# Feed-forward rows prepared two batches ahead, and the first product moved among the last attention work

## The chip, the core and the metric

The kernel runs on one core of one Trainium2 chip. The metric is the device time of one execution in microseconds (us), the median of the runs shown. The core's engines are TensorE (PE, with its weight loads shown as PEld), VectorE (DVE), ScalarE (ACT), GpSimd (POOL) and SyncE (SP), which here only issues DMAs. Each engine runs its own instruction list in order and waits on semaphores for the others.

## What is computed

A transformer layer with adaptive layer norms on x of 16 batches x 256 tokens x 256 channels, in float32. Cut to what matters:

```python
mod = (_silu(L0_c) @ L0_wmod).reshape(L0_c.shape[0], 6, 1, -1)
sa, ca, ga, sb, cb, gb = (mod[:, 0], mod[:, 1], mod[:, 2], mod[:, 3], mod[:, 4], mod[:, 5])
h = _layernorm(x, axis=-1) * (1 + ca) + sa
x = x + ga * _L0_attn_ref(h, ...)            # 16 heads, causal softmax, latent keys and values
h = _layernorm(x, axis=-1) * (1 + cb) + sb   # the feed-forward rows
x = x + gb * _L0_ffn_ref(h, ...)
# _L0_ffn_ref, all 256 tokens are selected:
scores = jnp.einsum('bsd,d->bs', hidden_states, router_weight) + router_bias[0]
weights = jax.nn.sigmoid(top_scores)
h = jax.nn.gelu(jnp.einsum('bkd,df->bkf', selected, w1) + b1)      # 256 -> 1024
processed = jnp.einsum('bkf,fd->bkd', h, w2) + b2                  # 1024 -> 256
weighted = processed * weights[:, :, None]
out = flat.at[flat_idx].add(weighted.reshape(b * K, d))
```

## The kernel before

The program has four stages that all engines pass together: weights and modulation rows, projections of all batches, attention, feed-forward. Between stages `leave` and `enter` make each engine wait until all others have left. A batch is two tiles (t) of 128 tokens. Precise matmuls are made of three passes (`three`, L409 to L414): each operand is split into a rounded high part and a low remainder, made by ACT (a Copy) and DVE (a subtraction).

**Attention** goes batch by batch over 8 pairs of heads (p); a pair's scores on PE (L568) are masked on DVE, exponentiated on ACT, normalised on POOL (L1410), turned on PE two pairs later (L579) and weighed with the latent rows once per four pairs (`weigh`, L594); `round_o` on ACT (L1216) and `split_o` on DVE (L908) split the result for `project` on PE (L412 to L414). POOL also finishes the rotary part of the queries (L1395 to L1400) and adds the gated result into x (`add_out`, L1435). In the last batch the feed-forward is prepared: `variance(0)` and `normed2(0)` on DVE in pair 6 with `rstd(0)` on POOL between them, w1 and w2 rounded whole on ACT (L1247, pairs 6 and 7), the low part of w1 on DVE in pair 7 (L946) ahead of `invert` of that pair. After the attention POOL makes the rows of batch 0 (`modulate`, L1422 and L1428).

**Feed-forward**, per batch b: `up` on PE is 48 matmuls in 4 quarters g (bank g), which ACT turns into `act_hi` and `act_full` with four Gelu instructions a quarter (L1283) and DVE into `act_lo` (`split_act`, L1025). `down` on PE is 48 matmuls in 4 quarters, each waiting for its `act_lo`; between quarters 1 and 2 stands `turn_h(b+1)`, four transposes (L658) of the next batch's rows, which ACT rounds (`round_h`, L1272) and DVE splits (`split_h`, L1020) for the next `up`. `mix` on DVE (L1033 to L1039) takes the result of `down`, weights it with the router's sigmoid and adds the rows; `finish` on POOL gates it (L1471) and adds x (L1474), and SP stores it.

The order is written out by hand. DVE's list for batch b: mix(b-1), variance(b+1), act_lo 0, normed2(b+1), act_lo 1, 2, 3, score(b+1) (L1013), split_h(b+1). ACT's: Gelus of b, router(b+1) (L1291, which waits for score), round_h(b+1). POOL's: rstd(b+1) (L1415), modulate(b+1), finish(b-1). The rows `h2` have two slots, so the second half of `modulate` (the shift) waits until `mix` has read the slot.

Of the kernel before, what the change touches and what calls it, by code (L numbers as in the profile page):

```python
# [26 lines left out]
F32 = mybir.dt.float32  # L27
F32R = mybir.dt.float32r
# [22 lines left out]
def adaln_layer(nc, x, wq_a, q_norm_w, wq_b, wkv_a, kv_norm_w, wkv_b, wo, router_w, router_b,  # L51
# [3 lines left out]
    with ExitStack() as ctx:  # L55
# [54 lines left out]
        qn_t1 = sb("qn_t1", [P, B * S], F32, a_ctx)  # L110
# [11 lines left out]
        c_nat = sb("c_nat", [B, 4, D], F32, s_ctx)  # L122
# [40 lines left out]
        gate_a = sb("gate_a", [P, D], F32, a_ctx)  # L163
# [12 lines left out]
        gated = sb("gated", [P, NT * D], F32, a_ctx)  # L176
# [140 lines left out]
        def _(sp):  # L317
# [49 lines left out]

            def load_h(b, slot):
                sp.dma_start(mod_h[:, slot, :], mod_rows[bass.ds(b, 1), D:3 * D].broadcast_to([P, 2 * D])).then_inc(ld_modh[slot], 16)

            def load_g(b, slot):
                sp.dma_start(mod_g[:, slot, :], mod_rows[bass.ds(b, 1), 3 * D:4 * D].broadcast_to([P, D])).then_inc(ld_modg[slot], 16)
# [14 lines left out]
            for slot in range(2):  # L387
                load_h(slot, slot)
                load_g(slot, slot)
# [16 lines left out]
        def _(pe):  # L406
# [229 lines left out]

            queries(0, 0)
# [14 lines left out]
            enter(pe, "tensor", 3)  # L652

            def turn_h(b, slot):
                pe.wait_ge(f_h2, b + 1)
                for k in range(KD):
                    for t in range(NT):
                        last = nc.tensor.transpose(bank[6][:, k * S + t * P:k * S + t * P + P],  # L658
                                                   h2[:, slot, t * D + k * P:t * D + k * P + P], ident[:, :])
                last.then_inc(f_ht, 1)  # L660

            def up(b, first=False):
                pe.wait_ge(f_hsplit, b + 1)
                for g in range(NF // 2):
                    if not first:
                        pe.wait_ge(f_act, (b - 1) * (NF // 2) + g + 1)
                    for j in range(2):
                        f = 2 * g + j
                        for k in range(KD):
                            w = slice(k * DFF + f * P, k * DFF + f * P + P)  # L670
                            last = three(bank[g][:, j * S:j * S + S], (w1_hi[:, w], w1_lo[:, w]),
                                         (h2_hi[:, k * S:k * S + S], h2_lo[:, k * S:k * S + S]), k == 0, k == KD - 1)
                    last.then_inc(f_up, 1)
# [30 lines left out]
        def _(dve):  # L704
# [221 lines left out]
            def attention(b, first=False, last=False):  # L926
                for p in range(NP):
# [602 lines left out]
```

## Time and profile before

| what | us |
|---|---|
| median of 3 runs (lowest to highest) | 972.91 (970.94 to 974.54) |
| the profiled execution, device time | 972.74 |
| its span in the trace | 970.8 |
| busy in the span: PE | 898.6 (93%) |
| busy: POOL, ACT, DVE | 684.7, 626.3, 624.9 |

The span is what the trace covers; the device time of that execution is 1.94 us longer. Busy shares are averages over four stages with different limits. The last of them, from some 756 us on, is the feed-forward.

### The profile page before, as it was taken

The page shows a single profiled execution, that of the slowest core. Times are in us where ns is not written, and L with a number is a line of the kernel's source. Part 1 is how long each engine was busy: PE and PEld are TensorE (multiplying, and loading weights), DVE is VectorE, ACT ScalarE, POOL GpSimd, SP SyncE. Part 2 cuts the span into 40 slices and gives each one's busy share as a digit, 9 for nine tenths or more (in the row PEclk, how much of TensorE's full clock was granted, in tenths as well). Part 3 has the DMA queues.
Part 4 walks back from the last instruction along what each step waited for, and adds up shares of the span by engine and source line. Part 5 has one row for each costly group of instructions (what it writes and reads, how often), then busy time and mean ns, then how long its engine had stood idle before and what let it go on. Part 6 is the DMA issues. An engine that isn't in the chain of part 4 may idle for free.

```text
span 970.8 us, 24242 instructions
## 1 busy us (share of the span) xinstructions
PE 898.6 (93%) x6920; PEld 801.9 (83%) x6920; DVE 624.9 (64%) x2746; ACT 626.3 (65%) x2103; POOL 684.7 (71%) x896
## 2 busy tenths in 40 slices
PE   4887969999999999999999999999996888889996
PEld 1555647899899899999999989989985888889996
DVE  2268645676676666766766766766765666667673
ACT  1326756777777777877877777777764544555552
POOL 2016548888888888888888888888884366666564
PEclk9559989999999999999999999999999899999998
DMA  9900000000000000000000000000003011111111
GB/s 278 240 0 2 0 6 2 1 8 0 5 5 0 5 5 0 5 5 0 5 5 0 5 5 0 5 5 0 5 21 117 12 55 47 39 49 54 54 44 39
DMA packets 23534, 27.61 MB, mean 28 GB/s; under 512 B 2016, under 2 KB 20528, under 8 KB 23248
## 3 DMA queue, kind: packets, MB, share of 16 engines
q1 hardware_dynamic: 22656, 26.68, 9.2%
q10 hardware_dynamic: 816, 0.54, 0.2%
q0 software_dynamic: 32, 0.03, 0.1%
q8 instruction: 13, 0.21, 0.1%
q14 instruction: 17, 0.14, 0.0%
HBM read 22.99 MB, written 4.26 MB: 28 GB/s over the span
## 4 chain that ended last, share of the span: by engine, by line
PE 69%; POOL 12%; issue 8%; DVE 6%; SPq 2%; ACT 1%; DMA 1%; POOLq 0%; DVEq 0%; ACTq 0%
PE bank L568 17%; PE bank L594 9%; PE bank L579 8%; PE bank L414 5%; PE bank L412 5%; PE bank L413 5%; PE bank L547 3%; PE bank L548 3%; PE bank L553 3%; PE bank L554 3%; PE bank L549 3%; POOL h_m L1422 3%; POOL f_rstd L1415 2%; PE bank L498 1%; POOL h L1428 1%
## 5 line engine op out<-in xcount | busy, mean ns | idle before, releaser
L1410 POOL TENSOR_TENSOR probs<-probs,row_inv 128x256 f32<-128x256 f32 (+1 forms) x256 | 209.4, 839 | 43.1 <-DVE row_inv L904 35.5
L1194 ACT ACTIVATE probs<-scored,row_min 128x128 f32<-128x128 f32 (+1 forms) x512 | 226.6, 446 | 2.2 <-DVE row_min L878 1.1
L876 DVE CUSTOM_DVE_ANT_0 scored<-bank,mask_pad 128x128 f32<-128x128 f32 x256 | 73.3, 286 | 119.6 <-issue 108.4
L1204 ACT ACTIVATE pt<-bank 128x384 f32<-128x384 f32 x128 | 63.0, 493 | 120.6 <-PE bank L579 120.6
L568 PE MATMUL bank<-key_t,query 128*128 (+2 forms) x512 | 109.3, 336 | 1.0 <-POOL query L1400 1.0
L1398 POOL TENSOR_TENSOR query<-pe_rot,pe_cos 64x256 f32<-64x256 f32 x128 | 93.0, 727 | 24.2 <-ACT query L1184 18.9
L1395 POOL TENSOR_TENSOR pe_rot<-pe_rot,rope 128x256 f32<-128x256 f32 x128 | 96.1, 751 | 18.2 <-DVE pe_rot L889 14.0
L579 PE MATMUL bank<-ident,probs 128*128 128x128 f32 x768 | 106.0, 275 | 1.6 <-POOL probs L1410 1.1
L878 DVE CUSTOM_DVE_ANT_0 scored<-bank,mask_pad 128x256 f32<-128x256 f32 x256 | 107.5, 420 | 0.0
L579 PEld LDWEIGHTS bank<-ident,probs 128*128 128x128 f32 x768 | 91.0, 141 | 17.1 <-POOL probs L1410 6.1
L568 PE MATMUL bank<-key_sw,query 128*128 (+2 forms) x512 | 105.0, 328 | 0.0
L1400 POOL TENSOR_TENSOR query<-pe_rot,pe_cos 64x256 f32<-64x256 f32 x128 | 93.9, 734 | 10.0
L1194 ACT ACTIVATION_READ_ACCUMULATOR probs<-scored,row_min 128x1 f32 x512 | 97.4, 190 | 0.0
L1283 ACT ACTIVATE act_hi<-bank,b_col 128x256 fp32r<-128x256 f32 x128 | 66.8, 522 | 43.5 <-PE bank L414 43.5
L594 PE MATMUL bank<-pt,lat_now 128*64 128x256 f32 (+1 forms) x1024 | 90.3, 329 | 0.0
L888 DVE TENSOR_TENSOR pe_cos<-bank,rope 128x256 f32<-128x256 f32 x128 | 54.4, 425 | 53.4 <-PE bank L554 49.9
L547 PE MATMUL bank<-q_hi,wq_hi 128*128 128x256 f32 x256 | 83.3, 325 | 4.4 <-ACT q_hi L1166 2.3
L568 PEld LDWEIGHTS bank<-key_sw,query 128*128 128x128 f32 x512 | 77.7, 192 | 6.7
L594 PEld LDWEIGHTS bank<-pt,lat_now 128*64 128x64 f32 x1024 | 64.1, 137 | 22.8 <-issue 0.2
L412 PE MATMUL bank<-wout_hi,o_hi 128*128 128x256 f32 x256 | 72.9, 285 | 6.1 <-DVE o_lo L908 6.1
L568 PEld LDWEIGHTS bank<-key_t,query 128*128 128x128 f32 x512 | 69.2, 193 | 7.4 <-issue 5.3
L414 PE MATMUL bank<-wout_lo,o_hi 128*128 128x256 f32 x256 | 73.4, 287 | 0.0
(169 smaller groups left out, 2756.5 us busy)
## 6 DMA issues: line engine op xcount, KB each, us to landing
x_sb<-in_L_attn_hidden_states SPq DMA_DIRECT2D x4, 1024.0 KB, 12.5
mod_h<-mod_rows SPq DMA_DIRECT2D x16, 256.0 KB, 3.5
out_x<-f_out SPq DMA_DIRECT2D x16, 256.0 KB, 2.2
key_t<-in_L_attn_wo SPq DMA_DIRECT2D x1, 2048.0 KB, 17.6
gate_a<-mod_rows SPq DMA_DIRECT2D x16, 128.0 KB, 2.9
qn_t<-in_L_ffn_w SPq DMA_DIRECT2D x2, 1024.0 KB, 6.8
mod_g<-mod_rows SPq DMA_DIRECT2D x16, 128.0 KB, 2.9
qn_t<-in_L_wmod SPq DMA_DIRECT2D x1, 1536.0 KB, 9.6
```

Of the source, the lines that this page charges most:

```text
L412: mm(out_ap, lh, rh, start=start, stop=False, **kw)
L414: return mm(out_ap, lh, rl, start=False, stop=stop, **kw)
L547: mm(dst[tile], wq_hi0[:, w[tile]], q_hi0[:, :], start=(tile == 0), stop=False, skip_group_check=True)
L568: last = mm(bank[1 + j][:, q0:q0 + n], query[:, p % 2, j * S + q0:j * S + q0 + P], key, start=(q0 == 0), stop=True, skip_group_check=True)
L579: last = nc.tensor.transpose(bank[3 + j][:, n * P:n * P + P], probs[:, p % 2, j, n * P:n * P + P], ident[:, :])
L594: last = mm(bank[5 + i // 2][64 * j:64 * j + 64, (i % 2) * S + S - n:(i % 2) * S + S], lat_now[:, k * KL:k * KL + KL], pt[:, i, j, c0:c0 + ...
L878: v.tensor_tensor_reduce(out=o[:, P:SCORE], in0=s[:, P:SCORE], in1=mask_pad[:, :], scale=-SCALE, scalar=3.0e38, op0=ALU.add, op1=ALU.min, ...
L1194: last = a(probs[:, p % 2, j, c], scored[:, p % 2, j, c], ACT.Exp, scale=-1.0, bias=row_min[:, p % 2, n:n + 1], accum_out=row_sum[:, p % 2 ...
L1395: g.tensor_tensor(pe_rot[:, p % 2, :], pe_rot[:, p % 2, :], rope[:, S:2 * S], ALU.mult).then_inc(pool_step, 1)
L1398: g.tensor_tensor(query[0:64, p % 2, S:2 * S], pe_rot[0:64, p % 2, :], pe_cos[0:64, p % 2, :], ALU.add).then_inc(pool_step, 1)
L1400: g.tensor_tensor(query[64:128, p % 2, 0:S], pe_rot[64:128, p % 2, :], pe_cos[64:128, p % 2, :], ALU.add).then_inc(a_query, 1)
L1410: last = g.tensor_tensor(part, part, inv[:, :, t:t + 1].broadcast_to([P, 2, n]), ALU.mult)
```

## The change

Five things are done.

1. In the feed-forward, the statistics and the normalising of the rows run two batches ahead rather than one. `modulate` is divided into `scale_rows` and `shift_rows`. DVE's list for batch b is now mix(b-1), act_lo 0, variance(b+2), act_lo 1, normed2(b+2), act_lo 2, 3, split_h(b+1), score(b+1). POOL's is shift_rows(b+1), finish(b-1), rstd(b+2), scale_rows(b+2).
2. ACT rounds the next rows (`round_h`) ahead of `router`, and DVE splits them ahead of `score`.
3. The rows of batch 0 are made during the last attention batch: variance in pair 0, rstd in pair 1, normed2 and scale_rows in pair 2, shift_rows in pair 4; the statistics of batch 1 in pairs 5 to 7.
4. w1 and w2 are rounded and split in eight pieces of 128x512; the first product of batch 0 (`up_part`) is done in four quarters between the last `turn_probs`, `weigh` and `project` of the attention. The Gelu table is loaded by a one-column instruction (`warm`) after the last `round_o`. `down(0)`, the Gelus of batch 0 and its act_lo no longer stand behind the stage boundary; the last `gate` and `add_out` come after them.
5. Memory is laid out anew for this (act_hi, act_lo, act_full and w2_lo share addresses with tiles that are free by then), and SP loads the first rows mod_h and mod_g at the start of the attention.

Core of the diff:

```diff
@@ SP
             enter(sp, "sync", 2)
+            for slot in range(2):
+                load_h(slot, slot)
+                load_g(slot, slot)
...
@@ PE
             attention(B - 1, last=True)
+            turn_h(0, 0)
             turn_probs(B - 1, NP - 2)
             project(B - 1, NG - 2, 1, (1,))
+            up_first(0)
             turn_probs(B - 1, NP - 1)
+            up_first(1)
             weigh(B - 1, NG - 1)
-            for half in range(2):
-                project(B - 1, NG - 1, half, (0, 1))
+            up_first(2)
+            project(B - 1, NG - 1, 0, (0, 1))
+            up_first(3)
+            project(B - 1, NG - 1, 1, (0, 1))
             leave(pe, "tensor")
...
-            turn_h(0, 0)
-            pe.wait_ge(f_w, 1)
-            up(0, True)
-            pe.wait_ge(f_w, 2)
             down(0, 0, first=True)
@@ DVE, last attention batch
-                    if last and p == NP - 2:
+                    if last and p == 0:
                         variance(0)
+                    if last and p == 2:
                         normed2(0, True)
+                    if last and p == 5:
+                        variance(1)
                     if last and p == NP - 1:
-                        dve.wait_ge(f_hi_w, 1)
-                        v.tensor_tensor(w1_lo[:, :], w1_nat, w1_hi[:, :].bitcast(F32), ALU.subtract).then_inc(f_w, 1)
+                        normed2(1)
+                        low_w(0)
+                        low_w(1)
...
             invert(B - 1, NP - 1)
+            split_h(0)
+            low_w(2)
+            low_w(3)
             keep_pt(B - 1, NP - 2)
             keep_pt(B - 1, NP - 1)
+            for n in range(4):
+                low_w(4 + n)
             for half in range(2):
                 split_o(B - 1, NG - 1, half)
-            for t in range(NT):
-                gate(B - 1, t)
             leave(dve, "vector")
@@ DVE, feed-forward
+            def products(b):
+                split_act(b, 0)
+                if not last_batches(b, 2):
+                    variance(b + 2)
+                split_act(b, 1)
+                if not last_batches(b, 2):
+                    normed2(b + 2)
+                split_act(b, 2)
+                split_act(b, 3)
+                if not last_batches(b, 1):
+                    split_h(b + 1)
+            def feed(b, slot, last=False):
+                mix(b - 1, 1 - slot)
+                products(b)
+                if not last:
+                    score(b + 1, 1 - slot)
...
+            dve.wait_ge(f_w, NF)
+            products(0)
+            for t in range(NT):
+                gate(B - 1, t)
+            enter(dve, "vector", 3)
...
             score(0, 0)
+            score(1, 1)
             feed(1, 1)
@@ ACT
                     if last and p >= NP - 2:
-                        act.wait_ge(ld_ffn[w], 16)
-                        a(hi[:, :], nat, ACT.Copy).then_inc(f_hi_w, 1)
+                        act.wait_ge(ld_ffn[0], 16)
+                        for n in range(2):
+                            high_w(2 * (p - NP + 2) + n)
...
+            round_h(0, True)
             keep_pt(B - 1, NP - 2)
             keep_pt(B - 1, NP - 1)
+            for n in range(4):
+                high_w(4 + n)
             for half in range(2):
                 round_o(B - 1, NG - 1, half)
+            a(warm[:, :], half_neg[:, 0:1], ACT.Gelu_apprx_tanh)
             leave(act, "scalar")
...
+            gelus(0, True)
+            round_h(1)
+            enter(act, "scalar", 3)
             router(0, 0)
             router(1, 1)
                     gelus(2 * i + 1 + slot)
+                    round_h(2 * i + 2 + slot)
                     router(2 * i + 2 + slot, slot)
-                    round_h(2 * i + 2 + slot)
@@ POOL, last attention batch
-                    if last and p == NP - 2:
+                    if last and p == 1:
                         rstd(0)
+                    if last and p == 2:
+                        scale_rows(0, 0, 1)
+                    if last and p == 4:
+                        shift_rows(0, 0)
+                    if last and p == 6:
+                        rstd(1)
@@ POOL, feed-forward
-            def feed(i, slot, last=False):
-                b = 2 * i + slot
-                if not last:
-                    rstd(b + 2)
-                    modulate(b + 2, slot, i + 2)
-                finish(b, slot, i)
+            def two_steps(i):
+                shift_rows(2 * i + 2, 0)
+                finish(2 * i, 0, i)
+                ahead(2 * i + 3, 1, i + 2)      # rstd, scale_rows
+                shift_rows(2 * i + 3, 1)
+                finish(2 * i + 1, 1, i)
+                if not isinstance(i, int) or i < B // 2 - 2:
+                    ahead(2 * i + 4, 0, i + 3)
...
+            scale_rows(1, 1, 1)
+            shift_rows(1, 1)
+            ahead(2, 0, 2)
+            add_out(B - 1)
+            enter(pool, "gpsimd", 3)
```

How this stands in the engines' lists, at two places. First POOL in one turn of the feed-forward (the copy ahead of the loop); before:

```order
L1415 TENSOR_TENSOR f_rstd<-f_var,half_neg 128x2
L1422 TENSOR_TENSOR h_m<-h_n,mod_h 128x256 x2
L1428 TENSOR_TENSOR h<-h_m,mod_h 128x256 x2
L1471 TENSOR_TENSOR f_gate<-f_mix,mod_g 128x256 x2
L1474 TENSOR_TENSOR f_out<-f_gate,x_sb 128x512
```

And POOL after, from the same place (L1475 is rstd, L1482 scale_rows, L1491 shift_rows, L1535 and L1538 finish):

```order
L1491 TENSOR_TENSOR h<-h_m,mod_h 128x256 x2
L1535 TENSOR_TENSOR f_gate<-f_mix,mod_g 128x256 x2
L1538 TENSOR_TENSOR f_out<-f_gate,x_sb 128x512
L1475 TENSOR_TENSOR f_rstd<-f_var,half_neg 128x2
L1482 TENSOR_TENSOR h_m<-h_n,mod_h 128x256 x2
```

The reciprocal deviations `f_rstd` stood first in a batch's list, ahead of `f_gate` and `f_out`, and stand behind them now. The other place is DVE's list of batch 1 of the feed-forward; before, from mix on (f_bn to f_var are variance, f_shift and h_n normed2):

```order
L1033 TENSOR_TENSOR f_sum<-bank,b_row 128x256 x2
L1035 TENSOR_SCALAR rout_w<-rout_t 128x2
L1039 SCALAR_TENSOR_TENSOR f_mix<-f_sum,rout_w,h 128x256 x2
L963 BN_STATS f_bn<-x_sb 128x6 x2
L718 MEMSET spare 128x1
L967 BN_AGGR f_stat<-f_bn 128x2 x2
L969 TENSOR_SCALAR f_var<-f_stat 128x2
L1025 TENSOR_TENSOR act_lo<-act_full,act_hi 128x512
L974 SCALAR_TENSOR_TENSOR f_shift<-f_stat,f_rstd 128x2
L980 TENSOR_SCALAR h_n<-x_sb,f_rstd,f_shift 128x256 x2
L1025 TENSOR_TENSOR act_lo<-act_full,act_hi 128x512 x3
```

And DVE after, from act_lo 0 of the batch on, behind the same mix:

```order
L1027 TENSOR_TENSOR act_lo<-act_full,act_hi 128x512
L988 BN_STATS f_bn<-x_sb 128x6 x2
L737 MEMSET spare 128x1
L992 BN_AGGR f_stat<-f_bn 128x2 x2
L994 TENSOR_SCALAR f_var<-f_stat 128x2
L1027 TENSOR_TENSOR act_lo<-act_full,act_hi 128x512
L999 SCALAR_TENSOR_TENSOR f_shift<-f_stat,f_rstd 128x2
L1005 TENSOR_SCALAR h_n<-x_sb,f_rstd,f_shift 128x256 x2
L1027 TENSOR_TENSOR act_lo<-act_full,act_hi 128x512 x2
L1022 TENSOR_TENSOR h_lo<-bank,h_hi 128x512
```

normed2 (f_shift, h_n) has moved from behind the first act_lo to behind the second, so that two act_lo and h_lo stand behind it, and h_lo now stands ahead of the score.

## Rows read from the trace of the kernel before

**Rows 1.** PE's timeline in the feed-forward: start, length, engine, line, instruction, [idle before, releaser]
```profile
806.10 0.66 PE L658 MATMUL bank<-ident,h 128*128 128x128 f32 x4 [1.24 <-POOL h L1428]
806.51 0.36 PE L412 MATMUL bank<-wq_hl,act_hi 128*128 128x256 f32 x1
...
819.12 0.66 PE L658 MATMUL bank<-ident,h 128*128 128x128 f32 x4 [1.23 <-POOL h L1428]
```
**Rows 2.** A stretch of the last attention batch: length, busy PE to POOL, PEclk, DMA
```profile
699.34:727.65 28.31, 28.31 (x240) 25.64 (x239) 17.66 (x95) 19.94 (x74) 24.86 (x33) 1.00 0.06 13
```
**Rows 3.** PE's timeline from the last scores to the first feed-forward product
```profile
736.74 0.45 PE L412 MATMUL bank<-wout_hi,o_hi 128*128 128x256 f32 x1 [2.40 <-DVE o_lo L908]
...
746.83 0.38 PE L412 MATMUL bank<-wout_hi,o_hi 128*128 128x256 f32 x1 [1.42 <-DVE o_lo L908]
...
750.00 0.38 PE L412 MATMUL bank<-wout_hi,o_hi 128*128 128x256 f32 x1 [1.47 <-DVE o_lo L908]
...
754.15 1.09 PE L658 MATMUL bank<-ident,h 128*128 128x128 f32 x4 [2.45 <-issue]
756.82 0.55 PE L412 MATMUL bank<-h_hi,wq_hi 128*128 128x256 f32 x1 [1.58 <-DVE h_lo L1020]
```
**Rows 4.** PE in stretches of the same place: length, busy, granted clock, DMA
```profile
736.70:740.40 3.70, 3.66 (x18) 0.54 0.00 0
756.80:760.60 3.80, 3.78 (x18) 0.50 0.00 0
```
**Rows 5.** DVE and ACT timelines between attention and the end of `down(0)`
```profile
737.07 2.88 DVE L946 TENSOR_TENSOR wq_lo<-qn_t,wq_hi 128x2048 fp32r<-128x2048 f32 x1
745.45 0.60 ACT L1216 ACTIVATE o_hi<-bank 128x512 fp32r<-128x512 f32 x1 [2.27 <-PE bank L594]
757.73 1.28 ACT L1283 ACT_TABLE_LOAD   x1
759.76 0.47 ACT L1283 ACTIVATE act_hi<-bank,b_col 128x256 fp32r<-128x256 f32 x1 [0.76 <-PE bank L414]
761.37 0.69 DVE L1025 TENSOR_TENSOR act_lo<-act_full,act_hi 128x512 fp32r<-128x512 f32 x1 [0.63 <-ACT act_full L1283]
770.56 0.76 DVE L1033 TENSOR_TENSOR f_sum<-bank,b_row 128x256 f32<-128x256 f32 x2 [0.92 <-PE bank L414]
```
**Rows 6.** POOL's timeline in the last attention batch
```profile
711.76 1.61 POOL L1410 TENSOR_TENSOR probs<-probs,row_inv 128x256 f32<-128x256 f32 x2 [1.12 <-DVE row_inv L904]
```
**Rows 7.** DVE's timeline in a batch of the feed-forward
```profile
809.73 0.76 DVE L1033 TENSOR_TENSOR f_sum<-bank,b_row 128x256 f32<-128x256 f32 x2 [0.81 <-PE bank L414]
810.60 0.88 DVE L1039 SCALAR_TENSOR_TENSOR f_mix<-f_sum,rout_w,h 128x256 f32<-128x256 f32 x2
812.61 0.69 DVE L1025 TENSOR_TENSOR act_lo<-act_full,act_hi 128x512 fp32r<-128x512 f32 x1
814.83 1.83 DVE L1025 TENSOR_TENSOR act_lo<-act_full,act_hi 128x512 fp32r<-128x512 f32 x2
```
**Rows 8.** POOL's timeline in the same batch
```profile
812.72 1.16 POOL L1415 TENSOR_TENSOR f_rstd<-f_var,half_neg 128x2 f32<-128x2 f32 x1 [3.25 <-DVE f_var L969]
815.06 2.20 POOL L1422 TENSOR_TENSOR h_m<-h_n,mod_h 128x256 f32<-128x256 f32 x2 [1.19 <-DVE h_n L980]
817.41 1.65 POOL L1428 TENSOR_TENSOR h<-h_m,mod_h 128x256 f32<-128x256 f32 x2 [0.16 <-POOL h_m L1422]
819.15 1.86 POOL L1471 TENSOR_TENSOR f_gate<-f_mix,mod_g 128x256 f32<-128x256 f32 x2
821.20 1.29 POOL L1474 TENSOR_TENSOR f_out<-f_gate,x_sb 128x512 f32<-128x512 f32 x1 [0.19 <-POOL f_gate L1471]
```
**Rows 9.** POOL's timeline elsewhere: the same instructions while DVE does other work or none
```profile
733.22 0.71 POOL L1415 TENSOR_TENSOR f_rstd<-f_var,half_neg 128x2 f32<-128x2 f32 x1 [0.17 <-DVE f_var L969]
743.18 1.42 POOL L1428 TENSOR_TENSOR h<-h_m,mod_h 128x256 f32<-128x256 f32 x2
954.23 1.43 POOL L1471 TENSOR_TENSOR f_gate<-f_mix,mod_g 128x256 f32<-128x256 f32 x2 [2.01 <-DVE f_mix L1039]
```

More of the change, by code:

```diff
@@ L635, in attention, with turn_h, up_part, up_first @@
                         project(*group(b, p, 8), 1, (1,))
+            def turn_h(b, slot):
+                pe.wait_ge(f_h2, b + 1)
+                for k in range(KD):
+                    for t in range(NT):
+                        last = nc.tensor.transpose(bank[0 if isinstance(b, int) and b == 0 else 6][:, k * S + t * P:k * S + t * P + P],
+                                                   h2[:, slot, t * D + k * P:t * D + k * P + P], ident[:, :])
+                last.then_inc(f_ht, 1)
+            def up_part(b, g):
+                for j in range(2):
+                    f = 2 * g + j
+                    for k in range(KD):
+                        w = slice(k * DFF + f * P, k * DFF + f * P + P)
+                        last = three(bank[g][:, j * S:j * S + S], (w1_hi[:, w], w1_lo[:, w]),
+                                     (h2_hi[:, k * S:k * S + S], h2_lo[:, k * S:k * S + S]), k == 0, k == KD - 1)
+                last.then_inc(f_up, 1)
+            def up_first(g):
+                pe.wait_ge(f_hsplit, 1)
+                pe.wait_ge(f_w, g + 1)
+                up_part(0, g)
             queries(0, 0)
@@ L688, in down, with up @@
                 done.then_inc(f_down, 1)
-            turn_h(0, 0)
-            pe.wait_ge(f_w, 1)
-            up(0, True)
-            pe.wait_ge(f_w, 2)
+            def up(b):
+                pe.wait_ge(f_hsplit, b + 1)
+                for g in range(NF // 2):
+                    pe.wait_ge(f_act, (b - 1) * (NF // 2) + g + 1)
+                    up_part(b, g)
             down(0, 0, first=True)
@@ L961, in variance @@
             def variance(b):
+                if isinstance(b, int) and b == B - 1:
+                    dve.wait_ge(gated_free, B + 1)
                 for t in range(NT):
@@ L1475, in finish, with ahead @@
                 pool.wait_ge(f_done, b + 1)
-            def feed(i, slot, last=False):
-                b = 2 * i + slot
-                if not last:
-                    rstd(b + 2)
-                    modulate(b + 2, slot, i + 2)
-                finish(b, slot, i)
-            rstd(1)
-            modulate(1, 1, 1)
-            feed(0, 0)
-            feed(0, 1)
-            with pool.Fori(1, B // 2 - 1) as i:
-                feed(i, 0)
-                feed(i, 1)
-            feed(B // 2 - 1, 0, last=True)
-            feed(B // 2 - 1, 1, last=True)
+            def ahead(b, slot, nth):
+                rstd(b)
+                scale_rows(b, slot, nth)
+            def two_steps(i):
[11 more added lines that the diff above has]
+            enter(pool, "gpsimd", 3)
+            two_steps(0)
+            with pool.Fori(1, B // 2 - 2) as i:
+                two_steps(i)
+            two_steps(B // 2 - 2)
+            finish(B - 2, 0, B // 2 - 1)
+            finish(B - 1, 1, B // 2 - 1)
 INS = ['L0_attn_hidden_states', 'L0_attn_wq_a', 'L0_attn_q_norm_w', 'L0_attn_wq_b', 'L0_attn_wkv_a', 'L0_attn_kv_norm_w',
```

137 lines of the change are left out of this document (63 added, 74 removed).

## The prediction, made before the changed kernel was run

> **What bounds the kernel now.** I read three views. First, PE's timeline in the feed-forward. Its period is 819.12 - 806.10 = 13.02 us a batch, and in each the transposes `turn_h` wait for POOL's last instruction of the rows [rows 1]. PE is otherwise without gaps there; the transposes start 1.24 us after the last matmul's modelled end, and since a matmul is shown as 0.28 us long while the next starts 0.12 us after it, what a wait costs is about 0.15 more, 1.39 us. So a feed-forward batch is 11.63 us of PE work and 1.39 us of waiting. Second, the same timeline where attention ends: before `project` PE waits 2.40, 1.42 and 1.47 us, before `turn_h(0)` 2.45 (the stage boundary behind `add_out`), before `up(0)` 1.58 [rows 3]; and twice the granted clock is near half, that is the 1.2 GHz level, for some 3.7 us: after the 2.40 and after the 2.45 with the 1.58 [rows 4]. `down(0)` ends at 770.45, just before the f_sum that waits for it [rows 5]. Third, the last attention batch: PE is busy all of 28.31 us, POOL 24.86 [rows 2], so POOL has little room for new work there.
>
> **The transition.** The chain before runs: `weigh` ends at 746.83 - 1.42 = 745.41 [rows 3]; o_hi, o_lo, `project`, o_hi, o_lo, `project`, gate, add_out, boundary, `turn_h(0)`, round, split, `up(0)` with half its matmuls at the low clock, `down(0)`. The sizes of its parts: from quarter 2 of `down` to the next f_sum are 809.73 - 806.51 = 3.22 us [rows 1, 7]; less some 0.35 of the last matmul's tail and DVE's wake, 24 matmuls of `down` take 2.87; the transposes take 806.51 - 806.10 = 0.41; so `up` takes 11.63 - 5.74 - 0.41 = 5.48 and a quarter of it 1.37. After, `up(0)` lies in four quarters among the waits, and `down(0)` hangs on ACT instead: weigh, o_hi, o_lo, `project` 0, o_hi, Gelu table, Gelu, act_lo 0.
>
> When does `weigh` end? (a) New on POOL in the last batch: rstd 0.71, scale_rows and shift_rows 1.42 each, by the rows without a neighbour on DVE [rows 9]: 3.55 us. POOL's idle time there is 28.31 - 24.86 = 3.45 us [rows 2], of which only five spells over 0.1 us, the longest of 1.12 [rows 6], sum to 2.18; the rest are gaps between instructions. So +1.4 us (0 to 3.6). (b) The 2.40 us wait [rows 3] comes from variance, rstd, normed2 and a whole w1 rounding in pair 6; these leave it: -1.3 (0 to -2.4). (c) w_lo of 2.88 us [rows 5] ahead of `invert` becomes normed2(1) and two pieces: -0.5. (d) `up_first(1)` ahead of `weigh`: +1.37. Sum +1.0: `weigh` ends at 746.4.
>
> From there: o_hi and o_lo 1.42 [rows 3], which hides `up_first(2)`, to 747.85; `project` of 12 matmuls 1.43 and its tail 0.17, to 749.45; o_hi 0.60 to 750.05; table load 1.28 [rows 5] and a one-column Gelu, some 0.2, to 751.55; from the first Gelu to the end of act_lo 0 761.37 + 0.69 - 759.76 = 2.30 [rows 5], to 753.85; 0.13 to PE. `down(0)` starts at 753.98. `up_first(3)` and the second `project` end some 1.5 us before that. Up to its f_sum, `down(0)` takes 2.87 + 0.41 + 3.22 = 6.5; variance(2) stands before act_lo 1, +0.4. f_sum(0) could start at 760.9 against 770.56 [rows 5]: **-9.7 us**. DVE however first does two gate and four score instructions of 128x256 (by two f_sum in 0.76 [rows 7], 2.3 us), partly while it would wait: **+1.0** (0 to 2.3). The six other weight pieces cost nothing while `weigh` and `project` keep PE; uncovered, a piece costs a quarter of 2.88, 0.72. The mod loads on SP stand ahead of a gate_a that is wanted a batch later.
>
> **The loop.** The wait of 1.39 at `turn_h` goes: shift_rows needs only mix(b-1), and the rows are there 3 us before PE wants them. What is late next? normed2(b+2) waits for rstd(b+2), which POOL now does behind shift_rows(b+1) and finish(b-1), and both begin with mix(b-1). Queued behind normed2 on DVE are act_lo 2 and 3, for which PE waits in quarters 2 and 3 of `down(b)`, which ends the batch. So a ring is closed, from f_sum to f_sum:
> - mix, 811.48 - 809.73 = 1.75 [rows 7], and 0.09 to POOL;
> - shift_rows 1.65 (1.42 to 1.65) [rows 8, 9], gap 0.09;
> - f_gate 1.75 (1.43 to 1.86) [rows 8, 9], gap 0.19;
> - f_out 1.29 [rows 8], gap 0.19;
> - rstd 0.71 (to 1.16) [rows 8, 9]; the low end, since DVE is then waiting for it;
> - from rstd's end to act_lo's start 814.83 - 813.88 = 0.95 [rows 7, 8];
> - act_lo 2, 0.92, half of the 1.83 of two beside h_m (0.69 alone) [rows 7], 0.13 to PE;
> - quarters 2 and 3 to the next f_sum, 3.22 as above.
>
> Sum **12.93 us** against 13.02: PE still waits, 1.3 us, at another place. The bounds are 12.15 with every low end and 13.7 with every high one. The ring holds for 13 batches (normed2(b+2) exists up to b = 13): 13 x -0.09 = **-1.2 us** (-11.3 to +8.8). Before, 14 batches waited; the fourteenth no longer does: **-1.4**. ACT's and DVE's swap of router, score and the splits takes nothing off this ring: h_lo is ready 2 us before `up`.
>
> POOL and DVE do slow each other. In [rows 7, 8] two act_lo and two h_m begun at 814.83 and 815.06 end at 816.66 and 817.26: 2.43 us where alone they take 1.3 and 1.4 one after the other. That is nearly a queue, not a share. The Trainium skill (SBUF — State Buffer, Who interferes with whom) says so outright: a VectorE instruction with two SBUF inputs and a GpSimd one that reads SBUF exclude each other for a whole instruction, and the one that comes first wins. By that rule act_lo 0 would stand between shift_rows and f_gate, and act_lo 1 between f_gate and f_out, and the ring would be about 13.1 rather than 12.93, the time 2.3 us more than below; the trace agrees with the rule here.
>
> **Sum.** Against the profiled execution of 972.74 (span 970.8 and 1.94 around it): -9.7 + 1.0 - 1.2 - 1.4 = -11.3, so 961.4; the median of the runs lies 0.17 higher, so **961.5 us** (rounded).
>
> **Rivals.**
> - *The loop gets its whole wait back* (the change does all it says): period 11.63, 13 x 1.3 = 17 us less, 944.6. It needs finish to be off the path, and POOL's list says it is not. 6 in 100.
> - *The transition gives half*: POOL's and DVE's new work in the last batch delays pairs by its full 3.6 us plus DVE's 2 us, or ACT reaches the Gelus late because eight pieces of rounding stand in its list. +4 to +6 us: 966.5. For it: POOL's 24.86 of 28.31. Against: the pairs with `weigh` leave gaps. 14 in 100.
> - *The clock falls in the new waits*: PE waits 1 to 2 us five times in the transition; two spells like [rows 4] cost 18 matmuls x 0.1 us each, +3.6: 965. Against: full clock after waits of 1.42 and 1.47 [rows 3]. 10 in 100.
> - *Slower*: the ring is longer than before because all of POOL's part of it runs beside DVE. The gain outside the ring is 10.1 us over 13 batches, so it turns at 13.02 + 0.78 = 13.8; all high ends give 13.7, with a further blocked act_lo 14.2, and then 978. Against: DVE has nothing to do while f_out and rstd run. 5 in 100.
> - *The change does not move the time* (within 0.5%): this needs two of the rivals above together. Included there.
>
> **How the numbers follow.** My forecast has 65 in 100; its own range is the ring at 12.6 to 13.25 (-4 to +4) with the transition's 2 us: 956 to 967. To leave out no more than 2 in 10 the range takes in the half transition and the clock: **955 to 968.5**. About 0.5%, 4.9 us, is what a measurement of this kernel can tell from no change. Faster by more: the forecast, nearly all of the clock's case, the whole-wait case and half of the half transition, 0.86. Within 0.5%: 0.10. Slower: 0.04.
>
> **What would show it.** In the profile after: in the feed-forward PE's idle time stands before a `down` matmul with DVE's act_lo as releaser, no longer at `turn_h`; DVE's f_shift waits about 2 us for POOL's f_rstd in each batch; f_rstd takes 0.7, not 1.16; the period is 12.6 to 13.25. `up(0)` lies in four pieces before the last `project`, at full clock; `down(0)` starts near 754 and waits for ACT's Gelus; the last batches, 14 and 15, run without a wait. I am wrong if the period is near 11.6 or over 13.3, or if the first `down` starts later than 758.

## The result, and the profile after

The changed kernel takes 960.54 us (median of 4 runs, 956.75 to 961.9) against 971.92 us in the runs of before beside it: ratio 0.9875, 95% interval 0.9836 to 0.9913. Forecast were 961.5 us and 955 to 968.5. The profiled execution took 961.9 us, its span is 960.1 us against 970.8. So the total is right, but three of its terms are not (the first three rows of the table below miss by 2.3, 1.4 and -3.4 us), and that they cancel is luck. From f_sum to f_sum (the start of DVE's f_sum of a batch) the span divides so:

| part | before | after | measured | forecast |
|---|---|---|---|---|
| start to f_sum of batch 0 | 770.56 | 764.17 | -6.39 | -8.7 |
| first period | 13.12 | 14.43 | +1.31 | -0.09 |
| next twelve periods | 12 x 12.975 | 12 x 12.60 | -4.5 | -1.1 |
| period that begins with batch 13 | 13.02 | 11.77 | -1.25 | -1.4 |
| last period and end | 11.14 + 7.26 | 11.32 + 7.23 | +0.15 | 0 |
| sum | 970.8 | 960.1 | -10.7 | -11.3 |

The loop first. DVE's and POOL's timelines in a batch after (start, length, engine, line, instruction, [idle before, releaser]; of DVE the instructions of the ring and act_lo 0 and 1), which answer to [rows 7, 8], and the one wait of PE in that batch, which answers to [rows 1]:

```profile
829.04 0.76 DVE L1069 TENSOR_TENSOR f_sum<-bank,b_row 128x256 f32<-128x256 f32 x2 [0.84 <-PE bank L425]
829.91 0.88 DVE L1075 SCALAR_TENSOR_TENSOR f_mix<-f_sum,rout_w,h 128x256 f32<-128x256 f32 x2
831.98 0.87 DVE L1027 TENSOR_TENSOR act_lo<-act_full,act_hi 128x512 fp32r<-128x512 f32 x1 [1.19 <-ACT act_full L1343]
834.08 0.68 DVE L1027 TENSOR_TENSOR act_lo<-act_full,act_hi 128x512 fp32r<-128x512 f32 x1
836.81 0.16 DVE L999 SCALAR_TENSOR_TENSOR f_shift<-f_stat,f_rstd 128x2 f32<-128x2 f32 x1 [2.05 <-POOL f_rstd L1475]
837.73 1.29 DVE L1027 TENSOR_TENSOR act_lo<-act_full,act_hi 128x512 fp32r<-128x512 f32 x2
841.60 0.76 DVE L1069 TENSOR_TENSOR f_sum<-bank,b_row 128x256 f32<-128x256 f32 x2 [0.75 <-PE bank L425]
```

```profile
830.87 1.43 POOL L1491 TENSOR_TENSOR h<-h_m,mod_h 128x256 f32<-128x256 f32 x2 [2.96 <-DVE f_mix L1075]
832.38 1.77 POOL L1535 TENSOR_TENSOR f_gate<-f_mix,mod_g 128x256 f32<-128x256 f32 x2
834.34 1.57 POOL L1538 TENSOR_TENSOR f_out<-f_gate,x_sb 128x512 f32<-128x512 f32 x1 [0.19 <-POOL f_gate L1535]
836.07 0.71 POOL L1475 TENSOR_TENSOR f_rstd<-f_var,half_neg 128x2 f32<-128x2 f32 x1 [0.16 <-POOL f_out L1538]
837.96 2.60 POOL L1482 TENSOR_TENSOR h_m<-h_n,mod_h 128x256 f32<-128x256 f32 x2 [1.18 <-DVE h_n L1005]
```

```profile
838.47 0.38 PE L423 MATMUL bank<-wq_hl,act_hi 128*128 128x256 f32 x1 [0.61 <-DVE act_lo L1027]
```

The ring stands there link by link: mix, h (shift_rows), f_gate, f_out, f_rstd, f_shift, act_lo 2, PE, f_sum. It sums to 1.75 + 0.08 + 1.43 + 0.08 + 1.77 + 0.19 + 1.57 + 0.16 + 0.71 + 0.95 + 0.74 + 3.13 = 12.56 us, which is this period. The summary of waits over the twelve periods (engine and line, what it waited for: us in total, times, longest) says that it is so in every batch; no `turn_h` waits any more:

```profile
DVE f_shift L999 <- POOL f_rstd L1475: 24.5, 12, 2.1
PE bank L423 <- DVE act_lo L1027: 6.9, 12, 0.6
```

Then the place where attention ends: PE's waits in order of time, to set beside [rows 3], with `weigh` (x32), and DVE's weight pieces that stand between:

```profile
736.49 0.38 PE L423 MATMUL bank<-wout_hi,o_hi 128*128 128x256 f32 x1 [0.80 <-DVE o_lo L927]
740.33 0.38 PE L423 MATMUL bank<-h_hi,wq_hi 128*128 128x256 f32 x1 [1.06 <-DVE h_lo L1022]
743.00 0.85 PE L590 MATMUL bank<-ident,probs 128*128 128x128 f32 x6 [0.99 <-DVE pt L916]
745.19 2.82 PE L605 MATMUL bank<-pt,lat_now 128*64 128x256 f32 x32
755.74 0.36 PE L423 MATMUL bank<-wq_hl,act_hi 128*128 128x256 f32 x1 [1.44 <-DVE act_lo L1027]
773.84 0.39 PE L423 MATMUL bank<-wq_hl,act_hi 128*128 128x256 f32 x1 [2.14 <-DVE act_lo L1027]
```

```profile
738.33 1.29 DVE L1014 TENSOR_TENSOR wq_lo<-qn_t,wq_hi 128x512 fp32r<-128x512 f32 x2
740.20 2.19 DVE L1014 TENSOR_TENSOR wq_lo<-qn_t,wq_hi 128x512 fp32r<-128x512 f32 x2
```

The wait of 2.40 us [rows 3] is 0.80, but there are two new ones, of 1.06 us for h_lo and 0.99 us for pt, and `weigh` ends at 748.01 instead of 746.4; 0.37 us of this is a later start of the whole batch (699.71 instead of 699.34). From there to `down(0)` it is 7.73 us, forecast 7.58. Granted clock (last columns: PEclk, DMA share, GB/s) is full from 728 to 764, where [rows 4] have 0.54 and 0.50. While PE has matmuls to do it falls once, to about half, the 1.2 GHz level, after the 2.14 us wait in the first period:

```profile
728.00:764.00 36.00, 30.66 (x250) 27.48 (x247) 24.01 (x72) 20.55 (x54) 19.07 (x22) 1.00 0.22 75
774.00:776.00 2.00, 2.00 (x12) 2.00 (x13) 2.00 (x6) 0.00 (x0) 1.92 (x2) 0.61 0.25 74
776.00:778.00 2.00, 2.00 (x12) 2.00 (x11) 0.21 (x2) 0.30 (x1) 0.00 (x0) 0.54 0.00 0
778.00:780.00 2.00, 2.00 (x19) 2.00 (x19) 1.36 (x5) 0.08 (x1) 0.00 (x0) 1.00 0.00 0
```

### The profile page after: what moved, and what is told of

It is laid out like the page before. It is cut to its first block, busy times and chain, and to the rows that moved or that the text cites. A ratio compares the mean times of both kernels' runs of the same rounds, so it can differ in the third digit from the quotient of the medians.

```text
span 960.1 us, 24251 instructions
## 1 busy us (share of the span) xinstructions
PE 899.4 (94%) x6920; PEld 802.5 (84%) x6920; DVE 619.0 (64%) x2752; ACT 627.0 (65%) x2110; POOL 683.6 (71%) x896
## 4 chain that ended last, share of the span: by engine, by line
PE 70%; POOL 12%; issue 6%; DVE 6%; SPq 2%; ACT 2%; DMA 1%; POOLq 0%; DVEq 0%; ACTq 0%
PE bank L579 17%; PE bank L605 9%; PE bank L590 8%; PE bank L423 5%; PE bank L425 5%; PE bank L424 5%; PE bank L558 3%; PE bank L559 3%; PE bank L564 3%; PE bank L565 3%; PE bank L560 3%; POOL f_out L1538 2%; POOL f_gate L1535 2%; POOL h_m L1482 1%; PE bank L509 1%
## 5 line engine op out<-in xcount | busy, mean ns | idle before, releaser
L423 PE MATMUL bank<-wq_hl,act_hi 128*128 128x256 f32 x256 | 74.2, 290 | 10.7 <-DVE act_lo L1027 10.5
```

Of the source, the lines that this page charges most:

```text
L423: mm(out_ap, lh, rh, start=start, stop=False, **kw)
```

## The experiments

The start-up moves by up to 2.7 us between profiles, so stages are compared from the first scores of the last attention batch: 699.34 before, 699.71 after (697.01 to 699.71 in all profiles). Counted from there f_sum of batch 0 comes at 71.22 before and 64.46 after, the end of the span at 271.46 and 260.39.

**Is it a ring, and what does it cost?** Two orders that open it, one on POOL and one on DVE. The first:

```diff
  finish(b): f_gate
+            rstd(b + 3)
             f_out
- rstd(b + 3)
  scale_rows(b + 3)
```

> Only POOL's order is changed: rstd(b+2) stands between f_gate and f_out instead of behind f_out. Theory (the ring bounds the loop: mix, shift_rows, f_gate, f_out, rstd, normed2, act_lo 2, half of down): rstd ends about 1.6 us earlier (f_out 1.57 us and its gaps leave the ring), the ring is then about 11.0 us and below PE's own 11.7, which batch 14 shows without a wait (11.77). PE's wait before down's third quarter goes, the period falls from 12.60 to about 11.7, twelve times 0.9 us, and the 2.14 us wait of the first period falls with it: about 948.5 us, 946 to 951. Rival (what bounds the loop is that DVE and POOL exclude each other, whatever POOL's order): f_out now runs beside normed2 and act_lo and holds them up as long as it did before rstd; the period stays within 0.2 us of 12.6 and the time is 958 to 961.

The second:

```diff
  split_act(b, 1)
- normed2(b + 2)
  split_act(b, 2)
  split_act(b, 3)
+ normed2(b + 2)
  split_h(b + 1)
```

> Only DVE's order is changed: normed2(b+2) stands behind act_lo 2 and 3 instead of ahead of them, so that PE's half of down no longer waits for POOL's rstd. The chain of POOL's list is as long as before. Theory (it is act_lo's place behind normed2 that closes the ring): the same as with an early rstd, a period of about 11.7 and about 948.5 us (946 to 951); DVE's wait for rstd stays near 1 us a batch but nobody waits behind it. Rival (POOL's work in a batch bounds it, or scale_rows, now later, makes shift_rows late and with it turn_h): PE's wait returns at turn_h, the period is 12.3 or more and the time 957 to 963.

The second gives 947.93 us, ratio 0.9761 (0.9739 to 0.9783): all periods lie between 11.3 and 11.85 us, the first too (11.65), and from 780 us on PE waits for nothing. The theory had 948.5. So the ring is what bounds the loop, and it is closed by act_lo's place behind normed2. The first gives only half, 954.49 us (0.9828; 0.9807 to 0.985): periods near 12.25, 0.35 us less each, and a first period of 12.50 instead of 14.43, which is another matter (the first period, below). Its POOL and DVE timelines show why:

```profile
829.74 1.08 POOL L1475 TENSOR_TENSOR f_rstd<-f_var,half_neg 128x2 f32<-128x2 f32 x1
830.79 1.30 POOL L1540 TENSOR_TENSOR f_out<-f_gate,x_sb 128x512 f32<-128x512 f32 x1
830.85 1.26 DVE L999 SCALAR_TENSOR_TENSOR f_shift<-f_stat,f_rstd 128x2 f32<-128x2 f32 x1 [0.60 <-POOL f_rstd L1475]
```

f_out begins 0.06 us ahead of f_shift, and f_shift, 0.16 us long in after, takes 1.26 us; f_rstd takes 1.08 instead of 0.71. rstd was taken out of f_out's way, and f_shift was put into it: the rival's mechanism, with some 1.1 of the 1.6 us that were to be gained.

**What is the transition worth, and what the loop?** Each alone. The transition with the loop's order of before from batch 1 on:

```diff
- act0, variance(b+2), act1, normed2(b+2), act2, act3, split_h(b+1), score(b+1)    (DVE)
+ variance(b+1), act0, normed2(b+1), act1, act2, act3, score(b+1), split_h(b+1)
- shift_rows(b+2), finish(b), rstd(b+3), scale_rows(b+3)                           (POOL)
+ rstd(b+2), scale_rows(b+2), shift_rows(b+2), finish(b)
- gelus(b), round_h(b+1), router(b+1)                                              (ACT)
+ gelus(b), router(b+1), round_h(b+1)
```

> The transition is the changed one (rows of the first two batches prepared in the last attention batch, up(0) in quarters), but from batch 1 on the loop has the old order on DVE, ACT and POOL: rows one batch ahead. Theory (the loop's new order gives 12.98 - 12.60 us in each of twelve periods and 1.25 us in batch 14): f_sum of batch 0 at about 764, each period back to 13.0, so about 5 to 6 us more than the changed kernel, less up to 1 us because the first period has no ring: 965 us, 963 to 967.5. Rival (the transition gives nearly the whole gain and the loop's period fell because of it): 959 to 962, with periods near 12.6.

Measured 961.67 us, 0.99 (0.9879 to 0.9921): the theory had 965 and falls. The old order, which ran at 12.975 us before, runs at 12.71 us here, 12.56 and 12.96 in turn and 12.48 in the last three. Then the changed loop behind the transition of before (the same lines the other way round, with variance(2) and normed2(2) behind split_h(1)):

> The transition of the kernel before with the loop of the changed one: rows two batches ahead, split_h ahead of score, router behind round_h; the rows of batch 2 are prepared behind split_h(1). Theory A (the loop's gain is its own, 4.3 us from the first to the last f_sum, and adds to the transition's): first f_sum as before, twelve periods near 12.6, about 967 us (965.5 to 968.5). Theory B (the old order loses 2 to 3 us only with the phase that the old transition gives it, and the new order is worth 1.3 us): the periods are still 12.6, since the ring has no such race, and the time is 967 too; what tells A from B is that the two parts alone then sum to more (9.1 + 4) than both together give (10.4). Rival (without the new transition the ring starts late and stays late): periods of 12.9 or more, 970 to 973.

968.67 us, 0.9962 (0.9947 to 0.9977); twelve periods near 12.62, f_sum of batch 0 at 73.25 us (2.0 us later than before, the rows of batch 2 among its cost). Counted from the same scores to the end, the transition alone gives 271.46 - 261.48 = 10.0 us, the loop alone 271.46 - 267.95 = 3.5, both together 11.1: they do not add, as theory B had it. The sum alone does not decide for B, though: of the 2.4 us that are missing some 1.5, by estimate, are the fall of the clock in the first period of after, which neither of the two runs has there (first period, below). What speaks against A is the pace of the old order, 12.71 us and not 12.975. Behind the new transition the new order is worth 1.1 us, by estimate 2.6 without that fall.

**Why does the old order have more than one pace?** In the kernel with the old loop two batches in a row differ at one place. POOL's f_rstd and DVE's act_lo 0 in the slow one (first two rows) and in the fast one:

```profile
804.40 0.69 DVE L1027 TENSOR_TENSOR act_lo<-act_full,act_hi 128x512 fp32r<-128x512 f32 x1
804.45 1.20 POOL L1475 TENSOR_TENSOR f_rstd<-f_var,half_neg 128x2 f32<-128x2 f32 x1 [3.22 <-DVE f_var L994]
...
817.41 0.71 POOL L1475 TENSOR_TENSOR f_rstd<-f_var,half_neg 128x2 f32<-128x2 f32 x1 [3.14 <-DVE f_var L994]
817.45 0.69 DVE L1027 TENSOR_TENSOR act_lo<-act_full,act_hi 128x512 fp32r<-128x512 f32 x1
```

Whoever is 0.05 us ahead decides. If act_lo 0 is first, f_rstd takes 1.2 us; if f_rstd is first, it takes 0.71 and act_lo loses nothing. In [rows 7, 8] act_lo 0 is first. The kernel before has one batch of the other kind, from 874.76 us on, and its period is the only one of 12.60 us among 12.93 to 13.12 (DVE's and POOL's timelines):

```profile
877.74 0.71 POOL L1415 TENSOR_TENSOR f_rstd<-f_var,half_neg 128x2 f32<-128x2 f32 x1 [3.16 <-DVE f_var L969]
877.78 0.70 DVE L1025 TENSOR_TENSOR act_lo<-act_full,act_hi 128x512 fp32r<-128x512 f32 x1
879.63 1.75 POOL L1422 TENSOR_TENSOR h_m<-h_n,mod_h 128x256 f32<-128x256 f32 x2 [1.19 <-DVE h_n L980]
881.54 2.12 POOL L1428 TENSOR_TENSOR h<-h_m,mod_h 128x256 f32<-128x256 f32 x2 [0.16 <-POOL h_m L1422]
```

A first try to hold act_lo back in the kernel before, with three memsets, moved nothing:

> The kernel before, with one addition: three memsets of one column between variance(b+1) and the first act_lo of each batch on DVE. Theory (the pace of the old order hangs on a race: f_var is ready at the moment when DVE goes on to act_lo 0; if act_lo starts first, POOL's f_rstd takes 1.16 to 1.25 us, if f_rstd starts first it takes 0.71 and holds nobody up): the memsets hold act_lo 0 back by some 0.2 us, so f_rstd takes 0.71 us in every batch, f_shift comes 0.4 us earlier and the period is near 12.55 as in every second batch of the kernel with the new transition and the old loop, instead of 13.12 and 12.93: 14 x 0.45 = 6 us less, about 964.5 us (963 to 966.5). Rival (the shorter period behind the new transition comes from something else, and more work on DVE only adds): the period stays at 12.9 to 13.1 and the time is 970 to 973.

973.65 us, 1.0005 (0.9992 to 1.0017). act_lo 0 started 2.88 us after f_sum as before, since it waits for ACT's act_full and the memsets fit in ahead: it says nothing on the theory. The next held DVE for its own f_var:

```diff
  variance(b + 1)
+ dve.wait_ge(f_var_done, b + 2)
+ for _ in range(8):
+     carry_wait()
  split_act(b, 0)
```

> The kernel before, with DVE held back once a batch: behind variance(b+1) it waits for its own f_var and issues eight one-column memsets ahead of act_lo 0. (Three memsets without that wait left act_lo 0 where it was, since it starts when ACT's act_full ends.) Theory (the old order's pace hangs on who starts first, act_lo 0 or POOL's f_rstd): f_rstd starts first in every batch, takes 0.71 us instead of 1.16 to 1.25, the rows come 0.4 us earlier to turn_h and the period is 12.5 to 12.65 instead of 13.02: 14 x 0.4 = 5.6 us less, ratio 0.994, 963.5 to 967 us by the profile. Rival (act_lo 0, which is now later, only moves the collision to h_m, or f_rstd is slow for another reason): period 12.9 to 13.2, ratio 0.998 to 1.002.

968.6 us, 0.9949 (0.9935 to 0.9963): a wait and eight memsets more, and a faster kernel. Its groups of instructions (busy, mean ns of one, idle before) show f_rstd at 0.75 us on the mean of 14:

```profile
L1418 POOL TENSOR_TENSOR f_rstd<-f_var,half_neg 128x2 f32<-128x2 f32 x14 | 10.4, 746 | 49.5 <-DVE f_var L969 49.5
```

But the period falls to 12.83, not 12.6. POOL's and DVE's timelines show h beside act_lo 3:

```profile
812.54 2.19 POOL L1425 TENSOR_TENSOR h_m<-h_n,mod_h 128x256 f32<-128x256 f32 x2 [1.22 <-DVE h_n L980]
814.89 1.96 POOL L1431 TENSOR_TENSOR h<-h_m,mod_h 128x256 f32<-128x256 f32 x2 [0.16 <-POOL h_m L1425]
814.90 0.69 DVE L1025 TENSOR_TENSOR act_lo<-act_full,act_hi 128x512 fp32r<-128x512 f32 x1 [0.76 <-ACT act_full L1286]
```

h took 1.65 us in [rows 8], so some 0.3 of the 0.45 us won at f_rstd goes here. That h is long is not all of it, since in the batch of 12.60 us above it takes 2.12; but there h_m takes 1.75 us, and here 2.19 as in [rows 8]. Together f_rstd, h_m and h take 5.01 us in [rows 8], 4.86 here and 4.58 in the batch of 12.60. The same hold in the kernel with the old loop:

> The new transition with the old loop, and act_lo 0 held behind f_var in the same way. Theory (the race decides): the batches of 12.96 us become batches of 12.56 like the others, six or seven times 0.4 us, 2.5 us less than the same kernel without the hold: 959.2 us, as fast as the changed kernel or faster, so that the new order of the loop alone is worth nothing against an old order in which f_rstd always comes first. Rival (the alternation of 12.56 and 12.96 has to do with the two halves of the unrolled loop, not with who starts first): the alternation stays and the time is 961 to 962.5.

961.84 us, 0.9888 (0.9871 to 0.9905), no change against 961.67. f_rstd takes 0.71 us in both batches of a turn, the 12.96 become 12.73, the 12.56 become 12.60, and the first period grows from 13.18 to 13.59. So the race on f_rstd is part of the old order's pace, worth 0.5% in the kernel before; that it is all of it is refuted. The rest (12.83 against a mean of 12.62 in the two kernels with the hold) goes, by the rows above, with h_m and h beside the later act_lo; no run changed these alone, so this is not shown.

**Why was the transition late?** In the lists below low_w(n) splits a piece of w1 or w2, invert makes the reciprocal row sums of a pair and keep_pt copies its turned probabilities out of PE's result. First all but one of the w1 pieces on DVE moved back, with normed2(1) right behind invert(7):

```diff
- normed2(1), low_w(0), low_w(1), invert(7), split_h(0), low_w(2), low_w(3), keep_pt(6), keep_pt(7), ...
+ invert(7), normed2(1), low_w(0), split_h(0), keep_pt(6), low_w(1), keep_pt(7), low_w(2), low_w(3), ...
```

> Only the order around the last pair is changed: on DVE invert(7) stands ahead of normed2(1), one w1 piece ahead of split_h, one behind keep_pt(6), the others behind keep_pt(7); on ACT the third and fourth w1 rounding stand behind keep_pt(6). Theory (the weight pieces and normed2(1) in DVE's and ACT's lists made weigh late, not POOL's rows): the waits of 1.06 us before up(0) and 0.99 us before the last turn_probs fall to 0.3 or less each, weigh ends about 1.5 to 2 us earlier (746.0 to 746.5 against 748.01), f_sum of batch 0 comes as much earlier (762.2 to 762.7), and the loop is unchanged: about 958.7 us, 957.5 to 960. Rival (POOL's normalise and rows set the end of that stretch): weigh ends at 747.5 or later and the time stays at 960 to 961.

960.12 us, 0.9881 (0.986 to 0.9902); the first f_sum at 64.32 us against 64.46. The wait for pt was gone, but that for h_lo was 2.05 us, because h_n met POOL's normalise and took 1.73 us instead of 0.74. Then with normed2(1) behind keep_pt(7) and one piece ahead of invert(7):

```diff
+ low_w(0), invert(7), split_h(0), keep_pt(6), low_w(1), keep_pt(7), normed2(1), low_w(2), low_w(3), ...
```

> The changed kernel with another order around the last pair alone: one w1 piece ahead of invert(7) on DVE, split_h and keep_pt(6) right behind it, normed2(1) behind keep_pt(7); on ACT the third and fourth w1 rounding behind keep_pt(6). Theory (normed2(1) and three w1 pieces in DVE's list are the term of the transition that was sized wrongly): PE does not wait before up(0) and the last turn_probs (1.06 and 0.99 us in the changed kernel), weigh ends 2.1 us earlier after the start of the last attention batch, and so does the first f_sum (62.4 us against 64.46); the loop is as changed: 958.4 us (957 to 959.5). Rival (the first f_sum hangs on gate and scores): weigh earlier, but f_sum less than 1 us earlier and 959.5 to 961.

957.88 us, 0.985 (0.9834 to 0.9867). Both waits are gone, `weigh` begins 43.31 us after the scores instead of 45.48, and the first f_sum comes at 62.31 us; the theory had 62.4. The loop is as in after. That is the term which the forecast lacked. The stage shows it; the time as a whole is not clear of noise against after, whose interval is 0.9836 to 0.9913.

**The first period, and all together.** Gate ahead of normed2(2), add_out ahead of scale_rows(2), score(1) behind the first mix:

> The changed kernel with another order around the first down: gate stands behind act_lo 1 of batch 0, add_out on POOL ahead of scale_rows(2), and score(1) and its router behind the first mix; the loop is as changed. Theory (the first f_sum was late because gate and four score instructions stand ahead of it on DVE, one of them 1.50 us beside POOL's add_out, and the first period's 14.43 us follows from that, because act_lo 0 then meets shift_rows and f_gate): f_sum of batch 0 comes 1.8 us earlier after the start of the last attention batch (62.7 us against 64.46), the first period is 12.6: about 957 us, 955.5 to 958.5. Rival (f_sum hangs on down's end anyway and the first period is long because rstd(3) stands behind finish(0)): f_sum at most 0.5 us earlier, first period above 13.5, 959 to 961.

959.2 us, 0.9861 (0.9837 to 0.9886). The first period is 12.69 instead of 14.43, as the theory had it; f_sum of batch 0 comes 0.43 us earlier, not 1.8, since it now waits 0.75 us for PE: add_out held up h_n (1.64 us) and with it act_lo 2. The time as a whole is again not clear of noise against after.

What makes 14.43 us of the first period is for the most part the clock. The run with one memset between act_lo 2 and 3 (the last experiment) leaves gate and scores where they are. From its first f_sum to act_lo 2 it takes 8.93 us, exactly as after does, and PE waits 2.26 us ahead of the same matmul; yet the period is 12.89. DVE's act_lo 2 and next f_sum in after (first two rows), then the same with PE's wait and two stretches in the run with the memset:

```profile
773.10 1.29 DVE L1027 TENSOR_TENSOR act_lo<-act_full,act_hi 128x512 fp32r<-128x512 f32 x2
778.60 0.76 DVE L1069 TENSOR_TENSOR f_sum<-bank,b_row 128x256 f32<-128x256 f32 x2 [2.39 <-PE bank L425]
...
772.05 1.83 DVE L1027 TENSOR_TENSOR act_lo<-act_full,act_hi 128x512 fp32r<-128x512 f32 x2
772.79 0.38 PE L423 MATMUL bank<-wq_hl,act_hi 128*128 128x256 f32 x1 [2.26 <-DVE act_lo L1027]
776.01 0.76 DVE L1069 TENSOR_TENSOR f_sum<-bank,b_row 128x256 f32<-128x256 f32 x2 [0.84 <-PE bank L425]
...
772.00:774.00 2.00, 1.21 (x10) 1.22 (x11) 2.00 (x5) 0.00 (x0) 1.72 (x2) 1.00 0.45 150
774.00:776.00 2.00, 2.00 (x19) 2.00 (x19) 1.17 (x6) 0.30 (x1) 0.47 (x1) 1.00 0.11 35
```

From act_lo 2 to f_sum it is 5.50 us in after, at the lower clock, and 3.96 here, at full clock: 1.54 us. With the pieces late and with one piece first the clock falls in the same place, behind waits of 2.15 and 2.17 us, and the first period is 14.44 and 14.36. So gate and scores made the wait at `down`, which an early gate shortens to 0.55 us; by itself that is worth about 0.2 us (12.89 against 12.69, an estimate), and the rest is that the clock then stays full. The late f_sum came only partly from gate and scores. Then the three orders together (act_lo first, one piece first, gate early):

> Three reorderings together: normed2(b+2) behind act_lo 2 and 3; gate, add_out and score(1) as in the run with an early gate; and around the last pair only one w1 piece stands ahead of invert(7), normed2(1) stands behind keep_pt(7), the third and fourth w1 rounding on ACT behind keep_pt(6). If the three are independent: 947.9 for the first, 1.8 us less for the first f_sum, 1.5 us less for the wait ahead of up(0), that is about 944.5 us (943 to 946.5). Rival (what is taken from the transition comes back because down(0) then waits for ACT's Gelus or h_lo is held up elsewhere): 947 to 948.

944.87 us, 0.9707 (0.9681 to 0.9732), 15.7 us less than the changed kernel; periods 11.3 to 11.8 after a first one of 12.46.

**Who keeps whom out?** In after, POOL's h_m waits through two act_lo: 2.60 us beside 1.29. One memset between them:

```diff
  split_act(b, 2)
+ carry_wait()
  split_act(b, 3)
```

> The changed kernel with one memset of one column on DVE between act_lo 2 and act_lo 3. It is a look at who gets the port. Theory A (DVE keeps POOL out as long as it issues instructions with two inputs from SBUF back to back, and any instruction between lets POOL in): the first h_m runs between the two act_lo, h_m x2 takes less than 2.60 us, and act_lo 3 takes 1.2 us or more. Theory B (whoever is ready first gets it, and act_lo 3 is queued already when act_lo 2 ends): h_m x2 stays at 2.6 us and each act_lo at 0.69. The time is the same by both, 959.5 to 962.

959.41 us in a single run, so nothing is said of the time. Theory A holds: the two act_lo take 1.82 us, h_m 2.20.

```profile
835.19 1.82 DVE L1027 TENSOR_TENSOR act_lo<-act_full,act_hi 128x512 fp32r<-128x512 f32 x2
835.42 2.20 POOL L1483 TENSOR_TENSOR h_m<-h_n,mod_h 128x256 f32<-128x256 f32 x2 [1.18 <-DVE h_n L1005]
```

## Why the prediction was right, and where it was wrong

- **The wait at `turn_h` turns into a wait behind rstd**: right. PE waits at `down`, DVE 2.05 us for f_rstd, and f_rstd takes 0.71 us.
- **The ring, 12.93 us**: right as a mechanism (the run with act_lo first), 0.37 too long. Its high bound is added wrongly: with every high end of its list (f_gate 1.86, f_rstd 1.16) the sum is 13.49, not 13.7. Mis-sized were act_lo 2 with its way to PE, 0.92 + 0.13 forecast and 0.74 measured; h, 1.65 forecast and 1.43 measured; f_out, 1.29 forecast and 1.57 measured, since act_lo 1 begins 0.26 us ahead of it. The price for act_lo 2 was half of two that POOL had divided in [rows 7]; in the new order the two come back to back and POOL gets nothing in between. Over twelve periods the loop gained 3.4 us more than forecast, the largest of the three errors: 12 x (12.93 - 12.60) = 4.0, less 0.5 because the old periods are 12.975 on the mean and not 13.02.
- **The loop's gain belongs to its new order**: wrong as a cause. The step took 13.02 us as the old order's own pace; the runs showed that this pace hangs in part on which of f_rstd and act_lo 0 comes first, and that the new transition alone brings it to 12.71.
- **The transition, -8.7 us**: it was 2.3 us short. The steps from `weigh` to `down(0)` held within 0.15 us in sum. From first to last scores the last batch took 33.86 us against 32.88, 0.98 more, where +1.4 was forecast for POOL's rows; no run changed these rows alone. Mis-sized was the end of `weigh`, 1.6 us later than forecast (0.37 of it start-up), by the two waits for DVE; term (c) counted normed2(1) and the pieces as a gain of 0.5, and the run with one piece first took 2.1 us off. From `down(0)` to f_sum it took 8.43 us, with gate and scores, where 7.9 was forecast.
- **Gate and scores cost 1.0 us, and the rival of the falling clock**: ahead of f_sum they cost some 1.35 us, by estimate (the second half of `down(0)` begins at 759.69, 3.13 us later as in the ring is 762.82, and f_sum begins at 764.17). What they did behind it had no place in the forecast: they lengthened a wait of PE in the first period, and the clock fell there. That is the third rival, come true at another place than the transition: the first period is 1.83 us longer than the others, and 1.54 of these are the clock.
- **The rule of the Trainium skill**: its page SBUF — State Buffer (Who interferes with whom) has VectorE and GpSimd keep each other out for whole instructions. The rows above bear it out but for one meeting, f_rstd 0.04 us ahead of act_lo 0, where neither took longer than alone (0.71 and 0.69 us). The ring of 13.1 us that the prediction names by this rule did not come, and its working is not given there (two whole act_lo of 0.69 on top of the low ends would be 13.53). act_lo 0 met the end of h (0.87 us instead of 0.69) and cost f_gate 0.34 us (1.77 against 1.43), and act_lo 1 cost f_out 0.28 us, neither its whole length.

## What to carry to other kernels

Where a step is moved, write down what then stands behind it in each in-order list: normed2, ahead of two act_lo for which PE waits, gave away 12.6 us here. In these runs most meetings of DVE and POOL made one of the two longer, and a faster order shifts the meetings, so a gain at one place must be read at the next one before it is counted. A period that comes out in two lengths in turn can be a sign of such a race, as 12.56 and 12.96 were here, and then the kernel's own pace is no fixed baseline; with the race taken out, 12.60 and 12.73 still took turns. A period that stands out, like the first one, is read together with the granted clock before a cause is named.

## What the runs showed of the hardware

A row of DVE instructions without a gap keeps POOL out for longer than one instruction. In the run with one piece first, two h_m (two h of the same size take 1.42 us alone [rows 9]) met the weight pieces and took 4.76 us:

```profile
742.35 1.29 DVE L1012 TENSOR_TENSOR wq_lo<-qn_t,wq_hi 128x512 fp32r<-128x512 f32 x2
742.58 4.76 POOL L1482 TENSOR_TENSOR h_m<-h_n,mod_h 128x256 f32<-128x256 f32 x2 [3.11 <-DVE h_n L1003]
743.55 2.49 DVE L1015 TENSOR_TENSOR w_lo<-qn_t,wq_hl 128x512 fp32r<-128x512 f32 x4
```

And the length of a wait alone does not tell whether the clock falls: 2.14 us was followed by a granted clock of 0.61 and 0.54 in after, while 2.26 us ahead of the same matmul in the run with one memset was followed by full clock, and so was, in the run with the new loop alone, a wait of 2.94 us (PE's timeline, then the stretch behind it):

```profile
781.88 0.39 PE L412 MATMUL bank<-wq_hl,act_hi 128*128 128x256 f32 x1 [2.94 <-DVE act_lo L1025]
```

```profile
782.00:784.00 2.00, 2.00 (x17) 2.00 (x18) 2.00 (x6) 0.00 (x0) 1.98 (x2) 1.00 0.34 71
```
